# Softmax weights split before they are turned, and turned by DMA; softmax and norms read PSUM in place

**Trace summary.** The page is one execution under the profiler, slowest core; times in us unless marked ns, Lnnn a source line. Parts: engine busy times, 40 slices in busy tenths (PEclk is TensorE's granted clock), DMA queues, the critical chain, the costliest instruction groups (busy, mean ns, idle before and its releaser), DMA issues.

```text
span 440.9 us, 9341 instructions; the slowest of 8 cores (431.4 to 440.9 us)
## 1 busy us (share of the span) xinstructions
PE 366.4 (83%) x3632; PEld 272.5 (62%) x3632; DVE 366.6 (83%) x1085; ACT 241.4 (55%) x490; POOL 201.0 (46%) x157
## 2 busy tenths in 40 slices
PE   0677879987999397795698999998798789889877
PEld 0444546744676285583586788876576576667654
DVE  3679997788778899986958876978977989999896
ACT  1575242342434684677276775745353468686772
POOL 3038376785695747254425316327547443330010
PEclk9998999998999789999789999999899989999899
DMA  7983000000004200035000004200001000000002
GB/s 200 304 250 119 29 1 0 1 3 0 1 0 84 98 0 3 1 60 157 1 0 2 1 3 177 93 1 0 1 1 36 2 1 1 20 2 1 20 22 88
DMA packets 8347, 19.73 MB, mean 45 GB/s; under 512 B 1008, under 2 KB 5232, under 8 KB 8304
## 3 DMA queue, kind: packets, MB, share of 16 engines
q1 hardware_dynamic: 8304, 19.14, 14.7%
HBM read 17.57 MB, written 1.57 MB: 43 GB/s over the span
## 4 chain that ended last, share of the span: by engine, by line
DVE 39%; PE 36%; DMA 7%; ACT 7%; issue 5%; POOL 3%; SPq 2%; DVEq 0%
PE psum L900 11%; PE psum L902 10%; PE psum L901 10%; PE psum L928 5%; DVE scores L717 5%; DMA stage_w<-weights 4%; DVE work L581 3%; DMA row<-rows 3%; DVE w_lo L507 3%; DVE at L637 2%; DVE eT_lo L507 2%; ACT work L795 2%; DVE abs_h L729 2%; DVE p_lo L507 2%; DVE e_s L664 2%
## 5 line engine op out<-in xcount | busy, mean ns | idle before, releaser
L900 PE MATMUL psum<-w_hi,hT_hi 128*128 128x384 f16 x264 | 88.9, 337 | 7.3 <-DVE work L581 5.4
L901 PE MATMUL psum<-w_lo,hT_hi 128*128 128x384 f16 x264 | 88.4, 335 | 0.0
L902 PE MATMUL psum<-w_hi,hT_lo 128*128 128x384 f16 x264 | 88.4, 335 | 0.0
L900 PE MATMUL psum<-hT_hi,w_hi 128*128 128x256 f16 x288 | 80.1, 278 | 7.0 <-DVE work L581 2.3
L902 PE MATMUL psum<-hT_hi,w_lo 128*128 128x256 f16 x288 | 80.0, 278 | 0.0
L901 PE MATMUL psum<-hT_lo,w_hi 128*128 128x256 f16 x288 | 80.0, 278 | 0.0
L871 ACT ACTIVATE scores<-scores,max_h 128x128 f32<-128x128 f32 x192 | 59.7, 392 | 15.0 <-DVE max_h L723 13.1
L487 POOL TENSOR_TENSOR p_lo<-work,p_hi 128x768 f16<-128x768 f32 x24 | 44.1, 1839 | 38.5 <-ACT p_hi L784 38.5
L421 POOL TENSOR_TENSOR rstd<-var_e,power 128x2 f32<-128x2 f32 x32 | 22.4, 702 | 74.2 <-DVE var_e L535 37.2
L784 ACT ACTIVATE p_hi<-work 128x768 f16<-128x768 f32 x32 | 26.9, 840 | 42.1 <-DVE work L581 30.8
L581 DVE SCALAR_TENSOR_TENSOR work<-psum,row 128x768 f32<-128x768 f32 x36 | 34.2, 951 | 9.5 <-PE psum L902 6.5
(11 more groups left out here) (124 smaller groups left out, 966.9 us busy)
## 6 DMA issues: line engine op xcount, KB each, us to landing
stage_w<-weights SPq DMA_DIRECT2D x19, 576.0 KB, 8.3
row<-rows SPq DMA_DIRECT2D x2, 960.0 KB, 14.7
x_cur<-x SPq DMA_DIRECT2D x4, 384.0 KB, 8.8
out<-work SPq DMA_DIRECT2D x8, 192.0 KB, 1.9
row<-rows SPq DMA_DIRECT2D x2, 576.0 KB, 5.8
adj_s<-adj SPq DMA_DIRECT2D x4, 128.0 KB, 12.5
lower<-adj_T SPq DMA_DIRECT2D x4, 128.0 KB, 12.3
row<-rows SPq DMA_DIRECT2D x1, 384.0 KB, 3.5
```

The lines of the kernel that those rows point to most:

```text
L900: nc.tensor.matmul(dst, lhs[0], rhs[0], start=first, stop=False)
L901: nc.tensor.matmul(dst, lhs[0], rhs[1], start=False, stop=False)
L902: return nc.tensor.matmul(dst, lhs[1], rhs[0], start=False, stop=last)
```

**Starting point.**

| what | value |
|---|---|
| measured times | 441.56, 441.99, 448.22 us |
| span of the profiled execution, slowest core | 440.9 us (cores 431.4 to 440.9) |
| TensorE matmuls busy | 366.4 us (83%) |
| VectorE busy | 366.6 us (83%) |
| ScalarE busy | 241.4 us (55%) |
| GpSimd busy | 201.0 us (46%) |
| granted TensorE clock, this core | 0.961 |
| VectorE on two columns: variance, shift, scale and negated maximum (lines 535, 540, 544, 548, 555, 620) | 4.3 + 5.1 + 3.8 + 1.3 + 5.0 + 2.2 + 4.1 = 25.8 us |
| GpSimd gains (line 427) and offsets (line 433), 16 each | 30.2 + 29.2 us |
| GpSimd masks and sum (lines 455, 461, 473) | 3.0 + 3.0 + 5.8 us |
| median from issue to landing: weights 576 KB, x 384 KB, adj 128 KB, stores 192 KB | 8.3, 8.8, 12.5, 1.9 us |

**Computes.**

```python
# x: (64, 128, 384), adj: (64, 128, 128); all float32
h = relu(layernorm(x));  x = x + digcn(h)       # passes 0, 1
h = relu(layernorm(x));  x = x + masked_mha(h)  # pass 2, 12 heads of 32
h = relu(layernorm(x));  x = x + directed(h)    # passes 3, 4
h = relu(layernorm(x));  x = x + biased_mha(h)  # pass 5, 12 heads of 32

# one pass of digcn
a = softmax(h @ h.T / sqrt(D)) * adj;  attn = a / (sum(a) + 1e-10)
ctx = (attn * upper) @ (h @ wl.T + bl) + diag(attn)[:, None] * (h @ ws.T + bs) \
      + (attn * lower) @ (h @ wr.T + br)
h = relu((ctx - mean) / sqrt(var + 1e-12) * g + beta)

# one pass of directed: u_left on and above the diagonal, u_right below it
u = where(upper_or_diag, h @ (h @ Wleft.T).T, h @ (h @ Wright.T).T) / sqrt(D)   # masked by adj
e = exp(u) * adj;  h = relu(norm((e / (sum(e) + 1e-10)) @ (h @ Wlin.T + b), sigma + 1e-3))

# masked_mha / biased_mha, per head
p = softmax(q @ k.T * scale + bias_or_mask);  out = p @ v     # biased_mha also @ Wo.T + bo
```

**Patch.**

- The exponentials are split in row layout: a high part by ScalarE (`eh`) and a low part by GpSimd (`el`), both from the float32 scores in SBUF into `e16`. One DMA transpose on the sync queue (`tr`) per graph and per third of the heads turns both parts, 128x1024 float16, into `eT`. The float32 transposes on TensorE (`pt`) and the two copies out of PSUM (`ph`, `pl`) are gone; so are the PSUM banks they used. In total there are 48 turns.
- The graph softmax of passes 0, 1, 3 and 4 works in place in PSUM (`ue`, `sm1`), the diagonal (`dg`) is taken from the transposed weights in PSUM, and the directed passes' norm reads its sums and its input from PSUM (the copy `cr` is gone).
- Directed scores: one predicated copy in PSUM puts the right scores below the diagonal, and one multiplication by a prepared mask follows, in place of two multiplications and a GpSimd addition.
- Gain, offset and ReLU of passes 0 and 3 are applied by ScalarE after the transpose, where they are per-partition columns (`gn`); passes 1 and 4 keep them on GpSimd.
- The small normalisation steps move from VectorE to GpSimd (variance, shift) or ScalarE (negated maxima).
- Later weight and row loads are issued from ScalarE's queue, weight slots go from 10 to 9, and every engine's order and every bank is new.

```diff
     if base == "u":
-        return "ue" if s in DIGCN else "ua"
+        return ("sm4",)
+    if base == "A":
+        return ("Al", "dg") if s in DIGCN else ("Al",)
     if base == "cx":
-        return "cc" if s in DIGCN else "cr"
+        return ("cc",) if s in DIGCN else ("zy",)
     if base == "v":
-        return "vl" if s == 2 else "vb"
+        return ("vl",) if s == 2 else ("vb",)
...
-        eT_hi = sb("eT_hi", [P, J, H, P], F16)
-        eT_lo = sb("eT_lo", [P, J, H, P], F16)
+        e16 = sb("e16", [P, J, C, 2, R * P], F16)
+        eT = sb("eT", [P, J, C, 2 * R, P], F16)
...
+        def uses_before(s, p):
+            return ((2, p - 1) if p else None) if s == 2 else ((5, p - 1) if p else (2, PAIRS - 1))
+        def uses(s, p):
+            return 1 + p + (PAIRS if s == 5 else 0)
+        def weights_in(kind, s, p):
+            t = of(kind, s, p)
+            if s in DIGCN:
+                return t[:, 0:J * P].rearrange("p (j i) -> p j i", j=J)
+            return t[:, 0:2 * J * P].rearrange("p (j w i) -> p j w i", j=J, w=2)[:, :, 0, :]
+        def sums_in(kind, s, p):
+            t = of(kind, s, p)
+            if s in DIGCN:
+                return t[:, J * P:J * P + J]
+            return t[:, 0:2 * J * P].rearrange("p (j w i) -> p j w i", j=J, w=2)[:, :, 1, 0]
...
+                elif kind[:2] == "tr":
+                    j, c = int(digits[0]), int(digits[1])
+                    sp.wait_ge(done["el"], nth[f"el{digits}", s, p])
+                    if uses_before(s, p):
+                        sp.wait_ge(done["pv"], nth[(f"pv{j}", *uses_before(s, p))])
+                    nc.sync.dma_start_transpose(eT[:, j, c, :, :], e16[:, j, c, :, :].rearrange("q k n -> q (k n)")
+                                                ).then_inc(turned[j][c], 16)
...
+                if kind == "xv" or kind == "cv" and s in DIGCN:
+                    of_part, eps = ("xa", LN_EPS) if kind == "xv" else ("ca", L0_EPS * (SA * SH) ** 2)
+                    gp.wait_ge(done[of_part], nth[of_part, s, p])
+                    last = nc.gpsimd.tensor_scalar(sigma[:, p, 1, :], mv[:, p, :, 1], eps, 1.0, ALU.add, ALU.mult)
+                    last.then_inc(done[kind], 1)
+                elif kind == "cs":
+                    gp.wait_ge(done["ca"], nth["ca", s, p])
+                    last = nc.gpsimd.tensor_tensor(sigma[:, p, 0, :], mv[:, p, :, 1], power[:, 1, :], ALU.pow)
+                    last.then_inc(done["cs"], 1)
+                elif kind == "cv":
+                    gp.wait_ge(done["cs"], nth["cs", s, p])
+                    last = nc.gpsimd.tensor_scalar(sigma[:, p, 1, :], sigma[:, p, 0, :], (D / (D - 1.0)) ** 0.5,
+                                                   L2_EPS * SA * SH, ALU.mult, ALU.add)
+                    last.then_inc(done["cv"], 1)
+                elif kind in ("xp", "cp"):
+                    of_part = "xv" if kind == "xp" else "cv"
+                    gp.wait_ge(done[of_part], nth[of_part, s, p])
+                    k = 2 if kind == "cp" and s in DIRECTED else 0
+                    last = nc.gpsimd.tensor_tensor(rstd[:, p, :], sigma[:, p, 1, :], power[:, k, :], ALU.pow)
+                    last.then_inc(done[kind], 1)
+                elif kind in ("xs", "zs"):
+                    of_part = "xp" if kind == "xs" else "cp"
+                    gp.wait_ge(done[of_part], nth[of_part, s, p])
+                    for g in range(J):
+                        last = nc.gpsimd.tensor_scalar(shift[:, p, g:g + 1], mv[:, p, g, 0:1], rstd[:, p, g:g + 1], -1.0,
+                                                       ALU.mult, ALU.mult)
                     last.then_inc(done[kind], 1)
...
+                elif kind[:2] == "el":
+                    j, c = int(kind[2]), int(kind[3])
+                    gp.wait_ge(done["eh"], nth[f"eh{j}{c}", s, p])
+                    last = nc.gpsimd.tensor_tensor(e16[:, j, c, 1, :],
+                                                   scores[:, j, R * c:R * c + R, :].rearrange("p h i -> p (h i)"),
+                                                   e16[:, j, c, 0, :], ALU.subtract)
...
                 elif kind == "cb":
-                    v.wait_ge(done["cc" if s in DIGCN else "cr"], nth["cc" if s in DIGCN else "cr", s, p])
-                    for g in range(J):
-                        last = nc.vector.bn_stats(stats[:, p, g, :], work[:, p, g, :])
+                    v.wait_ge(done["cc" if s in DIGCN else "cx"], nth["cc" if s in DIGCN else "cx", s, p])
+                    for g in range(J):
+                        part = work[:, p, g, :] if s in DIGCN else by_graph("cx", s, p)[:, g, :]
+                        last = nc.vector.bn_stats(stats[:, p, g, :], part)
...
+                elif kind == "as":
+                    v.wait_ge(adj_T_loaded[p], 16)
+                    v.wait_ge(adj_loaded[p], 16)
+                    v.wait_ge(masks_ready, 4)
+                    last = nc.vector.copy_predicated(lower[:, p, :, :],
+                                                     m_ge[:, :].bitcast(U32).unsqueeze(1).to_broadcast([P, J, P]),
+                                                     adj_s[:, p, :, :])
+                    last.then_inc(done["as"], 1)
+                elif kind == "uc":
+                    v.wait_ge(done["u"], nth["u", s, p])
+                    u = of("u", s, p)[:, 0:2 * J * P].rearrange("p (j w i) -> p j w i", j=J, w=2)
+                    last = nc.vector.copy_predicated(u[:, :, 0, :],
+                                                     m_lt[:, :].bitcast(U32).unsqueeze(1).to_broadcast([P, J, P]),
+                                                     u[:, :, 1, :])
+                    last.then_inc(done["uc"], 1)
                 elif kind == "ua":
-                    v.wait_ge(done["u"], nth["u", s, p])
-                    v.wait_ge(done["up"], nth["up", 3, p])
-                    v.wait_ge(done["lw"], nth["lw", 3, p])
-                    u = of("u", s, p)[:, 0:2 * J * P].rearrange("p (j w i) -> p j w i", j=J, w=2)
-                    nc.vector.scalar_tensor_tensor(out=e_s[:, p, :, :], in0=u[:, :, 0, :], scalar=U_SCALE,
-                                                   in1=s_bias[:, p, :, :], op0=ALU.mult, op1=ALU.mult)
-                    last = nc.vector.scalar_tensor_tensor(out=at[:, p, :, :], in0=u[:, :, 1, :], scalar=U_SCALE,
-                                                          in1=lower[:, p, :, :], op0=ALU.mult, op1=ALU.mult)
+                    v.wait_ge(done["uc"], nth["uc", s, p])
+                    v.wait_ge(done["as"], nth["as", 3, p])
+                    last = nc.vector.tensor_tensor(weights_in("u", s, p), weights_in("u", s, p), lower[:, p, :, :], ALU.mult)
                     last.then_inc(done["ua"], 1)
...
                 elif kind == "sm1":
                     v.wait_ge(done["ue"], nth["ue", s, p])
                     v.wait_ge(adj_loaded[p], 16)
-                    for g in range(J):
-                        last = nc.vector.tensor_tensor_reduce(at[:, p, g, :], e_s[:, p, g, :], adj_s[:, p, g, :], 1.0,
-                                                              0.0, ALU.mult, ALU.add, zsum[:, p, 1, g:g + 1])
+                    e = weights_in("u", s, p)
+                    for g in range(J):
+                        total = zsum[:, p, 0, g:g + 1] if s in DIGCN else sums_in("u", s, p)[:, g:g + 1]
+                        last = nc.vector.tensor_tensor_reduce(e[:, g, :], e[:, g, :], adj_s[:, p, g, :], 1.0, 0.0, ALU.mult,
+                                                              ALU.add, total)
                     last.then_inc(done["sm1"], 1)
...
                 elif kind == "sm4":
                     v.wait_ge(done["sm3"], nth["sm3", s, p])
-                    last = nc.vector.tensor_tensor(at[:, p, :, :], at[:, p, :, :],
-                                                   zsum[:, p, 3, :].unsqueeze(2).to_broadcast([P, J, P]), ALU.mult)
+                    last = nc.vector.tensor_tensor(at[:, p, :, :], weights_in("u", s, p),
+                                                   zsum[:, p, 2, :].unsqueeze(2).to_broadcast([P, J, P]), ALU.mult)
                     last.then_inc(done["sm4"], 1)
...
                 elif kind == "dg":
-                    v.wait_ge(done["sm4"], nth["sm4", s, p])
+                    v.wait_ge(done["Ah"], nth["Ah", s, p])
                     v.wait_ge(ident_ready, 1)
                     for g in range(J):
-                        last = nc.vector.tensor_tensor_reduce(e_s[:, p, g, :], at[:, p, g, :], ident[:, :], SA, 0.0,
+                        last = nc.vector.tensor_tensor_reduce(of("A", s, p)[:, (J + g) * P:(J + g + 1) * P],
+                                                              of("A", s, p)[:, g * P:(g + 1) * P], ident[:, :], SA, 0.0,
                                                               ALU.mult, ALU.add, diag[:, p, g:g + 1])
...
-                elif base == "pl":
-                    c = int(digits[1])
```

(180 more changed lines are left out.)

134 lines of the change are left out of this document (45 added, 89 removed), and 198 rows, old and new, of the table SCHEDULE.

**Estimate beforehand.** TensorE and VectorE shared the limit before (366 of 441 us each); TensorE alone was to bound after. 442 - 29 (transposes) + 5 (turns) = 418 us, VectorE's relief cancelled by GpSimd's queue; 400 to 442 in 8 cases of 10.

**Effect.** The edit saved 8.8% of the run time.

Six runs of the kernel after, beside six of the kernel before, took 402.6 to 427.5 us (median 413.05) against 439.0 to 448.2. In four of the six some cores ran at a lower TensorE clock (0.81 to 0.91), so all comparisons go by the undisturbed runs, and by these the time is 0.9123 of before (95% interval 0.9046 to 0.9201). On 442.0 us that is 403.2 us, 38.8 us less. In what follows every ratio is turned into a time in the same way, as a share of 442.0 us.

The account below looks back on a forecast made before the run.

Parts of the forecast that it names:

- VectorE's relief: VectorE, busy 366 us, ends near 290; worth a few microseconds of TensorE's idle, offset by GpSimd's longer queue.
- Removed work: Busy totals after the change: TensorE about 337 us, VectorE near 290, GpSimd 240 to 250, ScalarE about level.
- the split moved to GpSimd: GpSimd gets 48 subtractions of 128x512 at 1.2 us each, 59 us, scaled from 1,839 ns for 768 elements.
- ScalarE was to stay level: ScalarE's high parts move from PSUM to SBUF and one copy goes where column gains come; load about level.
- The operations in PSUM: VectorE's masked product and diagonal, 544 and 759 ns, fall towards the fused reduction's 285 ns; some 15 us together.
- the two-column steps: Two-column operations that VectorE loses, 25.8 us by the table.
- the negations: The 16 negations that VectorE loses, 6.9 us.
- TensorE loses 29.1 us and then bounds alone: TensorE loses 192 f32 head-score transposes, 29.1 us, leaving about 337 us; with VectorE near 290 us, TensorE alone bounds.
- the removed low parts: The 48 low parts that VectorE loses, 31.6 us.
- A turn takes 3 us and gives back about 5 us at the end: Each third of a head group waits for a DMA turn, taken as 3 us; about 5 us lost at the end.
- The strongest way to a slower time: 48 turns in one queue, 24 in the last 110 us; at 6 us each, 144 us there, kernel ends at 460.

**Why the direction was right and the sum was not.**

**The main cause.** The kernel is faster because VectorE and TensorE are occupied for less time, VectorE above all, in an order made for it. With TensorE given back 192 float32 transposes and VectorE 53 of the 70 us that it had shed, as constant reductions, the kernel took 433.3 us against 403.2 after and 442.0 before: 30.1 of the 38.8 us were lost again. The transposes and a first 29 us of VectorE work brought 12.6 of them, a further 24 us of VectorE work 17.4. The new order is needed to cash this in: 22 us of TensorE's and 18 us of VectorE's head work left out of the old kernel, with its old order, returned 3.6 us, and the new operations under TensorE's old order took some 486 us. The granted clock is no part of it: in the runs compared it was 0.95 to 0.97 before and after.

**Direction and chance: right.** Faster by over 2% was given 0.70, and the ratio is 0.9123. The forecast of 418 us with 400 to 442 holds the measured time, but against 403.2 us it was 15 us too long. That it came so near is luck in part: the transposes were priced some 19 us too high and the turns 6 us too low, and VectorE's relief, the larger part of the gain, was left out of the sum.

**Removed work: right in its totals.** VectorE was put near 290 us and measured 293, TensorE near 337 and measured 338 to 342 (on the cores granted 0.95 or more); GpSimd at 240 to 250, measured 250; the split moved to GpSimd at 1.2 us each, measured 1.20. ScalarE was to stay level: 241 to 247 us. Its high parts, 128x512, now come from SBUF and take 622 ns, where out of PSUM they took 591. The Trainium skill, "VectorE: DVE Perf Modes", section "The TRN2 errata", gives ScalarE a fixed 224 cycles from SBUF and 172 from PSUM; by that I would estimate 613 and 570 ns, and the rows agree within 4%.

**The operations in PSUM: right in size, wrong in reason.** The fused reductions were to fall from 544 and 759 ns towards 285 and came to 304 and 311. The prediction took the averages for what the operation costs with its operands in SBUF. But half of them took no more than 286 and 292 ns there, against medians of 298 and 312 ns in PSUM; the averages came from 12 of 48 that were held behind a GpSimd instruction, up to 1.9 us. No VectorE instruction that reads PSUM was held, before or after. So the gain is that VectorE no longer stands behind GpSimd, and the same holds in part for the two-column steps and the negations: of the 6.9 us of the negations some 4.3 were holding, by the same count of what each instruction took beyond the usual time of its group. The same section of "VectorE: DVE Perf Modes" in the Trainium skill has VectorE's fixed part smaller from SBUF (58 cycles) than from PSUM (120), 65 ns by my estimate; the medians agree in sign, with 12 and 20 ns.

**"TensorE loses 29.1 us and then bounds alone": the step that failed.** It took the row's 29.1 us one for one and gave VectorE's 70 us of relief only "a few microseconds". Put back into the kernel after, the 192 transposes cost 10.1 us (6 to 11 by single runs), not 29. VectorE work in about the amount of the removed low parts cost 10.4 us on its own, though VectorE had over 100 us of idle time there, and a further 24 us, on top of both, cost 17.4. An engine at 73% busy was off the limit by its share and in part on it by its place: with the reductions in front of the head output, TensorE's waits for that output grew from 3.6 to 7.8 us and those for turns from 10.9 to 13.5. Of a microsecond added on VectorE, a third was passed on in the one place and some 0.7 in the others; that the second sits more tightly on the chain is argued, not measured. The forecast weighed two totals against each other, where the chain of waits had given VectorE the larger share, 39% to 36%.

**"A turn takes 3 us and gives back about 5 us at the end": right in kind, too small.** A turn took 3.5 us to land (3.0 to 8.3) and 1.3 us of the sync queue to issue. Without the turns the kernel took 392.1 us, 11.1 less, twice the forecast. TensorE waited for turns six times in the trace, and the chain of the kernel after holds long ones at 142, 182, 234 and 378 us: three in the first head pass, where the prediction had put the cost at the end. The Trainium skill, "Advanced Engine Details and Errata", section "X-Bar Transpose (TRN2)", says that such a transfer is as fast as a plain one; the nearest row, the 192 KB stores at 2.0 us, would give an estimate of 2.7 us for 256 KB; the turn's 3.5 us is longer, so the trace does not quite bear it out.

**The strongest way to a slower time** was that 48 turns in one queue would need 6 us each. They did not: an issue took 1.3 us, and for 29 of the 48 the queue itself stood waiting for GpSimd's low part. Turns can still cost much in another way: with TensorE's old order under the new operations they landed in 3.2 us, but TensorE waited 32 us for them and the kernel took some 486 us.

**What stays open.** With all loads put back, 8.7 us of gain are left. They are shared by the orders, the shorter chains and VectorE, which was then still 16 to 20 us lighter than before, less what the turns cost there (TensorE waited 2.5 us for them in that run). The old operations were not run in the new order, so the shares are not measured. Nor is what the holding behind GpSimd cost the kernel before: some 37 us of it are gone from VectorE's busy time, but no run took it away by itself.

**What to carry to other kernels.**

Where two engines alternate on one chain, price a relief by what each shed, not by the busier one's row alone; and test it by putting the load back as constant work, which tells what it is worth in the order at hand. Work taken out of a fixed order may return almost nothing (3.6 us of some 40 here) until the order is made anew. Look at the shortest, median and longest of a row before its average is taken for a price: 544 ns were 286 ns and a few long waits behind another engine. A DMA in place of an engine's step was covered here only where the list had 5 to 8 us of other work between the split and its reader (5.7 us of issue and flight, 7.8 us from the high part on).

**What the runs showed of the hardware that was not expected.**

- VectorE instructions that read only SBUF were at times held until the GpSimd instruction under way had ended: 43 to 46 per core in the kernel before (46 to 49 us by my estimate), 13 or 14 in the kernel after (some 10 us). Of those that read PSUM none was. The low part `eT_lo` of 128x512 took 681 ns on average out of PSUM and 896 ns out of SBUF, with a median of 685 ns and a longest of 2.3 us; a single column took 298 ns on average and 156 ns in the median.
- TensorE's granted clock was on the whole lower in the runs in which it idled longer, and so went against the saving: 0.98 with 192 more transposes (49 us idle), 0.97 to 0.98 without the turns (53 us), 0.95 to 0.97 in the kernel after (57 to 61 us), 0.93 to 0.94 with the transposes struck from the old order (91 us), and 0.90 to 0.91 with the old order under the new operations (124 us). Which of the two brings the other about is not separated. TensorE's busy time for the same 3440 matmuls was 338 to 342 us at 0.95 to 0.97 and 353 to 362 us at 0.90 to 0.91.
- GpSimd's operations on one or two columns were not short: 339 ns for 128x1 and 699 to 704 ns for a power of 128x2. The 64 shifts alone are 20.7 us, and such steps were on the chain (shift 3%, the power, `rstd`, 3%).
- A DMA transpose held the sync queue for 1.3 us at its issue (median; 1.2 at least, 3.7 at worst).
